# Four-layer graph network on one core per graph: attention outputs turned by halves, last normalisation in three groups

## The diff under test

The first output is copied in two halves by VectorE, and the transposes of its first half stand ahead of the last four-head block of attention products. The first half of the second output is copied by VectorE once the first half of these products is done, and the second half by ScalarE. The scaling of the weights `w3a` stands behind the two divisions. The last normalisation goes by groups of 2, 2 and 4 tiles, each added to `x` for itself, with `wo` spread over both banks of its unit. On TensorE the products `softmax_adj(0)` and `softmax_adj(1)` stand ahead of the transposes, with the others moved one place up; `keep_clock` there goes from 14 to 8 products. VectorE copies feature tile 5 ahead of the first weight tile of the last stage, and 6 and 7 together ahead of the second.

```diff
@@ -38,10 +38,10 @@
 
     LN_ACT = T - 2
     THIRDS, HALVES = [(0, 2), (2, 4), (4, 8)], [(0, 4), (4, 8)]
-    LN_GROUPS = [THIRDS, THIRDS, HALVES, HALVES]
+    LN_GROUPS = [THIRDS, THIRDS, HALVES, THIRDS]
     ACT_ROWS = (3, 4, 5, 6)
     POOL_MASKS = 4
-    WARM = (11, 2, 14, 14, 4, 9, 3)
+    WARM = (11, 2, 14, 8, 4, 9, 3)
     assert D == P and NH == 2 and H == 8 and T == 8 and H3 == 4
 
 
@@ -281,6 +281,9 @@
         pm_used = sem("pm_used")
         weights = sem("weights")
         pv_half = sem("pv_half")
+        pv_bank = sem("pv_bank")
+        tmp_half = sem("tmp_half")
+        wo_part = sem("wo_part")
         tile_used = sem("tile_used")
         f2_part = sem("f2_part")
         rho_small = sem("rho_small")
@@ -472,7 +475,7 @@
             pool.wait_ge(pm_ready, T)
             for j in range(T):
                 nc.gpsimd.tensor_tensor(adjT[:, j, :], adjT[:, j, :], amT[:, :], ALU.subtract).then_inc(d_ready, 1)
-            for g in range(2):
+            for g in range(3):
                 norm(3, g)
 
 
@@ -607,14 +610,8 @@
                     wait_read(act, "score", j, HG * g + h4)
                     nc.scalar.activation(score_tile(n), score_tile(n), ACT.Exp).then_inc(weights, 1)
 
-            for k in range(NH):
-                u = wait_full(act, "pv", 1)
-                c = slice(k * HALF, (k + 1) * HALF)
-                ins = nc.scalar.activation(hT[:, c], u[:, c], ACT.Copy)
-                if k == 0:
-                    ins.then_inc(pv_half, 1)
-                else:
-                    freed(ins, "pv", 1)
+            u = wait_full(act, "pv", 1)
+            freed(nc.scalar.activation(hT[:, HALF:N], u[:, HALF:N], ACT.Copy), "pv", 1)
 
             def exp_adj(j):
                 act.wait_ge(d_ready, j + 1)
@@ -631,8 +628,8 @@
                 freed(nc.scalar.activation(hT[:, k * HALF:(k + 1) * HALF], u[:, 0:HALF], ACT.Copy), "oT", k)
             for j in range(1, 4):
                 exp_adj(j)
-            normalise(3, 0, x)
-            normalise(3, 1, x)
+            for g in range(3):
+                normalise(3, g, x)
             act.wait_ge(turned, 2)
             first_half(hT, "hT", 3)
             second_half(hT, "hT", 3)
@@ -882,6 +879,8 @@
                                      start=(j == 0), stop=(j == T - 1), tile_position=(0, 32 * h4), skip_group_check=True)
                 if k == 1:
                     last.then_inc(tile_used, HG)
+                elif b == len(BLOCKS) - 1:
+                    last.then_inc(pv_bank, 1)
 
 
             pe.wait_ge(stacked, 192)
@@ -913,21 +912,27 @@
             attend(len(BLOCKS) - 2, 1)
             pe.wait_ge(tile_used, T * H - HG)
             pe.sem_inc(full[uses["pv", 0][0]], 1)
+
+            def turn_out(k, g):
+                u = wait_free("oN", k) if g == 0 else U[uses[("oN", k)][0]]
+                for t in range(HT):
+                    n = k * HT + t
+                    last = pe.transpose(u[:, g * HALF + t * P:g * HALF + (t + 1) * P], (tmpT, hT)[g][:, n * P:(n + 1) * P], ident[:, :])
+                if g:
+                    filled(last, "oN", k)
+
+            pe.wait_ge(tmp_half, 1)
+            turn_out(0, 0)
             attend(len(BLOCKS) - 1, 0)
             attend(len(BLOCKS) - 1, 1)
             pe.wait_ge(tile_used, T * H)
             pe.sem_inc(full[uses["pv", 1][0]], 1)
-            for k in range(NH):
-                u = wait_free("oN", k)
-                for g, src in ((0, tmpT), (1, hT)):
-                    if k == 0 and g == 1:
-                        pe.wait_ge(pv_half, 1)
-                    else:
-                        made("pv", g)
-                    for t in range(HT):
-                        n = k * HT + t
-                        last = pe.transpose(u[:, g * HALF + t * P:g * HALF + (t + 1) * P], src[:, n * P:(n + 1) * P], ident[:, :])
-                filled(last, "oN", k)
+            pe.wait_ge(pv_half, 1)
+            turn_out(0, 1)
+            made("pv", 0)
+            turn_out(1, 0)
+            made("pv", 1)
+            turn_out(1, 1)
             for k in range(NH):
                 u = wait_free("oT", k)
                 made("oN", k)
@@ -939,13 +944,17 @@
                 made("oT", k)
                 for t in range(HT):
                     n = k * HT + t
-                    last = pe.matmul(u[:, t * P:(t + 1) * P], hT[:, n * P:(n + 1) * P], wT[:, 4, :], start=True, stop=True)
+                    at = t * P if k else (t // 2) * HALF + (t % 2) * P
+                    last = pe.matmul(u[:, at:at + P], hT[:, n * P:(n + 1) * P], wT[:, 4, :], start=True, stop=True)
+                    if (k, t) == (0, 1):
+                        last.then_inc(wo_part, 1)
                 filled(last, "wo", k)
 
 
             keep_clock(WARM[3])
             def softmax_adj(j):
                 u = wait_free("ca") if j == 0 else U[uses[("ca",)][0]]
+                wait_normalised(pe, 3, j)
                 pe.wait_ge(weights, E0 + j + 1)
                 for k in range(NH):
                     last = pe.matmul(half(u, k), hN[:, j, :], half(ring[:, j, :], k), start=(j == 0), stop=(j == T - 1),
@@ -956,8 +965,9 @@
                 u = wait_free("fts", t)
                 filled(pe.matmul(u[:, 0:H3 * P], hT[:, t * P:(t + 1) * P], fields["w3"], start=True, stop=True), "fts", t)
 
-            features_up(3, "hT", 3, between=lambda: softmax_adj(0))
+            softmax_adj(0)
             softmax_adj(1)
+            features_up(3, "hT", 3, between=lambda: softmax_adj(2))
             half_made(3)
             u = wait_free("f12")
             made("u12")
@@ -972,19 +982,19 @@
             u = wait_free("f2t")
             pe.wait_ge(f2_part, 1)
             filled(pe.transpose(u[0:H3, 0:P], f2p, ident[:, :]), "f2t")
-            softmax_adj(2)
+            softmax_adj(3)
             u = wait_free("f2b")
             made("f2t")
             filled(pe.matmul(u[:, 0:H3], f2top.to_broadcast([H3, P]), ident[0:H3, 0:H3], start=True, stop=True), "f2b")
             features(2)
-            softmax_adj(3)
+            softmax_adj(4)
             u = wait_free("rho")
             pe.wait_ge(rho_clipped, 1)
             filled(pe.transpose(u[0:H3 * T, 0:P], rhoN[:, :, :].rearrange("p h t -> p (h t)"), ident[:, :]), "rho")
-            for j in range(4, T):
+            for j in range(5, T):
                 softmax_adj(j)
-                if j < 6:
-                    features(j - 1)
+                if j < 7:
+                    features(j - 2)
             for t in range(5, T):
                 features(t)
 
@@ -1297,8 +1307,10 @@
             pm_done(T - 1)
 
             u = wait_full(dve, "pv", 0)
-            freed(V.tensor_copy(tmpT[:, :], u[:, :]), "pv", 0)
-            V.tensor_tensor(w3a.rearrange("p (h n) -> p h n", h=H3), w3, oma.unsqueeze(2).to_broadcast([P, H3, P]), ALU.mult).then_inc(w3a_ready, 1)
+            V.tensor_copy(tmpT[:, 0:HALF], u[:, 0:HALF]).then_inc(tmp_half, 1)
+            freed(V.tensor_copy(tmpT[:, HALF:N], u[:, HALF:N]), "pv", 0)
+            dve.wait_ge(pv_bank, 1)
+            V.tensor_copy(hT[:, 0:HALF], U[uses["pv", 1][0]][:, 0:HALF]).then_inc(pv_half, 1)
             for k in range(NH):
                 u = wait_full(dve, "oN", k)
                 o4 = u[:, :].rearrange("p (g t h d) -> p g t h d", g=2, t=HT, h=4)
@@ -1308,14 +1320,35 @@
                                           o4[:, g, :, :, 0:HD], rden[:, g, :, :].unsqueeze(3).to_broadcast([P, HT, 4, HD]), ALU.mult)
                 own_freed(ins, "oN", k)
 
+            V.tensor_tensor(w3a.rearrange("p (h n) -> p h n", h=H3), w3, oma.unsqueeze(2).to_broadcast([P, H3, P]), ALU.mult).then_inc(w3a_ready, 1)
             V.tensor_scalar(fields["b3"], fields["b3"], 1.0, None, ALU.add).then_inc(b3_ready, 1)
 
-            def add_wo(k):
-                u = wait_full(dve, "wo", k)
-                c = slice(k * HT, (k + 1) * HT)
-                own_freed(V.tensor_tensor(x[:, c, :], x[:, c, :], half_nodes(u), ALU.add), "wo", k)
-
-            layer_norm(3, x, ready=add_wo)
+            def add_wo(g):
+                a, b = THIRDS[g]
+                key = ("wo", a // HT)
+                if g == 0:
+                    dve.wait_ge(wo_part, 1)
+                    u = U[uses[key][0]]
+                else:
+                    u = wait_full(dve, *key)
+                s = slice(HALF, HALF + 2 * P) if g == 1 else slice(0, (b - a) * P)
+                ins = V.tensor_tensor(x[:, a:b, :], x[:, a:b, :], u[:, s].rearrange("p (t d) -> p t d", t=b - a), ALU.add)
+                if g == 0:
+                    own(ins)
+                else:
+                    own_freed(ins, *key)
+
+            add_wo(0)
+            statistics(3, 0, x)
+            add_wo(1)
+            coefficients(3, 0)
+            statistics(3, 1, x)
+            add_wo(2)
+            coefficients(3, 1)
+            statistics(3, 2, x)
+            coefficients(3, 2)
+            last_tiles(3, x)
+
             def features(t):
```

(4 more changed lines are left out.)

## The computation

```python
h = jnp.maximum(_layernorm(x), 0.0); x = x + L0(h, adj)   # ((1+eps) h + adj h) -> two-layer MLP
h = jnp.maximum(_layernorm(x), 0.0); x = x + L1(h, adj)   # normalised adjacency, one linear layer
h = jnp.maximum(_layernorm(x), 0.0); x = x + L2(h, adj)
#   L2: scores = q k / sqrt(16) + edge_bias, masked; softmax
#       out = einsum('bhij,bhjd->bhid', attn, v) -> (b, n, D); return out @ W_o.T
h = jnp.maximum(_layernorm(x), 0.0); x = x + L3(h, adj)
#   L3, per head: fts = h @ W;  f1 = fts @ w1 + b1;  f2 = fts @ w2 + b2
#       logits = f1[:, :, None] + f2[:, None, :]
#       coefs = a * softmax(leaky_relu(logits) + bias_mat) + (1 - a) * softmax(adj)
#       elu(coefs @ fts + bias + h);  mean over the heads
```

## The kernel as it stood

| | |
|---|---|
| measured, three runs | 315.6 us, 314.73 us, 331.01 us |
| profiled execution, its own time | 314.75 us |
| span of its slowest core (core 1) | 312.9 us (all cores 309.6 to 312.9) |
| busy over the span | TensorE 284.5 us (91%), VectorE 259.5 (83%), ScalarE 224.9 (72%), GpSimd 125.2 (40%) |
| busy from 204 to 210 us | TensorE 3.93 us of 6, VectorE 5.28, ScalarE 3.31, GpSimd 6.00 |
| busy from 210 to 216 us | TensorE 5.27 us of 6, VectorE 4.27, ScalarE 4.03, GpSimd 1.24 |
| busy from 216 to 224 us | TensorE 7.60 us of 8, VectorE 2.55, ScalarE 6.02, GpSimd 4.74 |
| busy from 224 to 242 us | TensorE 18.00 us of 18, VectorE 8.32, ScalarE 13.61, GpSimd 6.49 |
| mean granted TensorE clock, core 1 | 0.990 (1.00 in each stretch from 196 to 242 us, 0.98 from 242 to 313 us) |

### One profiled run, no edit

How to read it: one execution, slowest core, us unless ns; L and a number is a source line. 1 busy time by engine, 2 the same in 40 slices (tenths; PEclk the granted TensorE clock), 3 DMA queues, 4 the chain that set the end, 5 groups by cost and what they waited for, 6 DMA issues and landing times.

```text
span 312.9 us, 4352 instructions; the slowest of 8 cores (309.6 to 312.9 us)
## 1 busy us (share of the span) xinstructions
PE 284.5 (91%) x1594; PEld 157.7 (50%) x1594; DVE 259.5 (83%) x426; ACT 224.9 (72%) x272; POOL 125.2 (40%) x67
## 2 busy tenths in 40 slices
PE   6899999889989899798998899969999999999992
PEld 6356547624433344621111111138544689999992
DVE  1726799887999999999999999985344878999985
ACT  1675758649878887688888888856769566979612
POOL 1591399400000000699998889992840000000000
PEclk9799999999999999999999999999999999999998
DMA  6999500005999100000000000000004100000001
GB/s 171 315 324 346 181 0 2 1 1 201 127 126 128 23 4 0 3 2 0 0 0 4 0 0 3 0 0 2 0 23 189 60 0 2 1 2 0 2 0 67
DMA packets 6872, 18.09 MB, mean 58 GB/s; under 512 B 802, under 2 KB 1346, under 8 KB 6850
## 3 DMA queue, kind: packets, MB, share of 16 engines
q1 hardware_dynamic: 6852, 17.83, 22.1%
HBM read 15.70 MB, written 2.13 MB: 57 GB/s over the span
## 4 chain that ended last, share of the span: by engine, by line
DVE 42%; PE 41%; issue 11%; POOL 2%; DMA 2%; ACT 1%; DVEq 0%; POOLq 0%
PE U L1002 18%; DVE ring L1292 11%; DVE ring L1231 7%; DVE U L1239 6%; PE U L732 5%; DVE adjN L1292 5%; PE U L951 4%; DVE stat L1115 3%; PE U L709 3%; PE U L957 2%; DMA xin<-x_tiles 2%; PE U L998 2%; POOL stat L422 2%; DVE st L1048 1%; ACT hN L492 1%
## 5 line engine op out<-in xcount | busy, mean ns | idle before, releaser
L1002 PEld LDWEIGHTS U<-stacks,ring 128*128 128x128 f32 x512 | 57.6, 192 | 2.2 <-DVE stacks L1321 1.2
L1002 PE MATMUL U<-stacks,ring 128*128 128x129 f32 x512 | 57.8, 275 | 0.4 <-DVE stacks L1321 0.4
L441 POOL TENSOR_SCALAR m<-adjT 128x1024 f32<-128x1024 f32 x8 | 29.1, 3634 | 68.5 <-DVE mneg L1249 67.3
L1292 DVE SCALAR_TENSOR_TENSOR ring<-pm,col,U 128x1024 f32<-128x1024 f32 x44 | 53.0, 1277 | 0.0
L608 ACT ACTIVATE ring<-ring 128x1024 f32<-128x1024 f32 x44 | 46.5, 1057 | 6.5 <-DVE ring L1292 1.2
L497 ACT ACTIVATE ring<-U 128x1024 bf16<-128x1024 f32 x48 | 45.4, 1030 | 7.9 <-DVE mx L1229 5.6
L709 PE MATMUL U<-stacks 97*128 97x512 bf16 x128 | 38.7, 384 | 8.7 <-DVE ring L1292 5.5
L864 PE MATMUL U<-adjN,misc 128*128 128x512 bf16 x128 | 35.8, 379 | 3.8 <-DVE mx L1239 3.0
L732 PE MATMUL U<-adjT,hN 128*128 128x512 f32 x64 | 31.4, 626 | 3.0 <-ACT hN L492 2.9
L709 PEld LDWEIGHTS U<-stacks 97*128 97x128 bf16 x128 | 7.3, 97 | 48.3 <-DVE ring L1292 30.5
L1231 DVE TENSOR_TENSOR ring<-ring 128x1536 bf16<-128x1536 bf16 (+2 forms) x40 | 29.6, 755 | 2.0 <-ACT ring L497 1.4
(11 more groups left out here) (181 smaller groups left out, 455.8 us busy)
## 6 DMA issues: line engine op xcount, KB each, us to landing
adjT<-adj_cols SPq DMA_DIRECT2D x8, 512.0 KB, 10.7
adjN<-adj_rows SPq DMA_DIRECT2D x8, 512.0 KB, 18.0
stacks<-scratch_qk_parts SPq DMA_DIRECT2D x12, 256.0 KB, 14.1
scratch_qk_parts<-misc SPq DMA_DIRECT2D x2, 768.0 KB, 4.6
misc<-scratch_rho SPq DMA_DIRECT2D x3, 512.0 KB, 5.6
late_sb<-late SPq DMA_DIRECT2D x1, 900.0 KB, 21.0
xin<-x_tiles SPq DMA_DIRECT2D x2, 256.0 KB, 6.2
tmpT<-scratch_rho SPq DMA_DIRECT2D x1, 512.0 KB, 7.3
```

The lines of the kernel that those rows point to most:

```text
L441: nc.gpsimd.tensor_scalar(m0[:, :], adjT[:, j, :], 0.0, MASKED, ALU.is_equal, ALU.mult).then_inc(m0_ready, 1)
L1002: return pe.matmul(acc_of(h, t), ring[:, j, t * P:(t + 1) * P], vals[:, j, h, :], start=(j == 0 and t in (0, 3, 6)), stop=(j == T - 1), sk ...
L1292: ins = V.scalar_tensor_tensor(score_tile(n), pm[:, bass.ds(sign[h] + (j % 2) * 2 * N, N)], wabs[:, h:h + 1], u[:, :], ALU.mult, ALU.add)
```

## Measured

The kernel now needs 0.86% less time.

The changed kernel takes 313.46 us (median of 15 runs) against 315.77 us before (15 runs). The ratio is 0.9914, with a 95% interval of 0.9892 to 0.9935: faster by 0.9%. This ratio leaves out the executions that took 323.8 us or more (one before, three after); without them the medians are 315.74 and 313.29 us. The profiled execution took 313.26 us, its slowest core (core 1) 311.5 us.

The account below looks back on a forecast made before the run. TensorE was taken to bound the kernel from about 217 us on. Of 2.4 us gained at f12 only 0.7 pass there, but closed holes let the weighted sums start 2.3 us sooner: 315.2 - 2.3 = 312.9 us, range 311.2 to 315.0.

Parts of the forecast that it names:

- Attention outputs by halves: Second attention output: VectorE turns one half during the last four products, which start 0.35 us later; first turned bank full 0.4 us sooner.
- The weight scaling: Scaling of w3a on VectorE: 0.7 us behind GpSimd's subtractions instead of 2.74 beside them, within the wait for the output product.
- First addition 0.8 us sooner: Last normalisation: first residual addition starts near 212.1 us instead of 212.92 and covers two tiles instead of four.
- powers 1.8 us sooner: Last normalisation: sum, statistics and their GpSimd power of 1.04 us end about 1.8 us sooner.
- TensorE begins 1.7 us sooner: First softmax product: ScalarE's exponentials end near 215.2 us, so TensorE begins near 215.6 instead of 217.31, 1.7 us sooner.
- Two softmax products first: TensorE before f12: two products put first cover waits of some 0.7 us; with the 1.7 us earlier start, 2.4 us together.
- Only 0.7 us of it passes f12: From f12 on: f12 and ScalarE's work behind it, up to the copy of ca, come only about 0.7 us sooner.
- 0.9 us had been forecast: Ahead of the base products: TensorE's hole is about 0.9 us.
- The hole ahead of the sums: Before the weighted sums: the 0.38 us hole and the last feature tile's late eviction go; sums start 2.3 us sooner, near 244.1.
- The end at 312.9 us: End of the kernel: everything behind the weighted sums unchanged, so 315.2 - 2.3 = 312.9 us.
- The strongest way to the other side: Dense stretch behind fewer fillers: TensorE's clock falls to 1.2 GHz, 4 us at half speed, 317 us; no separate chance given.

## Afterwards

### Why the prediction was right

The names used here: f12 are the products that form f1 and f2; ca is the PSUM unit that gathers the softmax(adj) products, and the base products follow ScalarE's copy of it; all times are counted from the end of VectorE's last score operation, and are medians of eight cores.

The main cause: TensorE starts on the first normalised tile 1.71 us sooner, does two softmax(adj) products where it used to wait for the later tiles, and VectorE empties the last feature tiles in time. So the weighted sums, behind which TensorE never rests again, start 2.16 us sooner (39.96 us instead of 42.12, on all eight cores), and the rest runs as before (66.5 us before, 66.4 after). Medians moved by 2.31 us, from 315.77 to 313.46. The 2.16 us have two parts. The f12 products start 0.80 us sooner, of which ScalarE's chain behind them passes on 0.67 us to its copy of ca. And the stretch from that copy to the weighted sums shrank by 1.49 us, from 6.25 to 4.76.

Point by point:

- *Attention outputs by halves: 0.4 us at the first turned bank.* Measured 0.34 us. The last attention products started 0.33 us later behind four transposes, where 0.35 was forecast, and the half copies on two engines more than paid for it. These copies and the moved weight scaling were not undone by themselves; their share is read from the traces.
- *The weight scaling needs 0.7 us once GpSimd is done, and fits into a wait.* It took 0.69 us instead of 2.74, and the addition behind it still waited 0.20 us for the output product.
- *First addition 0.8 us sooner; powers 1.8 us sooner; TensorE begins 1.7 us sooner, held by ScalarE's exponentials.* Measured 0.78, 1.88 and 1.71 us. Of the 0.78 us, 0.34 come from the earlier turned bank and 0.44 from waiting for two output products instead of four. With two groups put back everything from the first product to the sums came 1.32 us later. The power on two columns took 0.73 us, not the 1.04 of four columns that the sum used; it hardly counted, because the coefficients were ready at 10.42 us and ScalarE was busy with its exponentials until 10.69.
- *Two softmax products first cover 0.7 us of waits.* TensorE did three products and eight transposes from its first product to f12 without a hole, 6.10 us, where before two products and the transposes took 5.19 us. A softmax product takes 1.72 us from its start to the next one's, so the waits covered are 5.19 + 1.72 - 6.10 = 0.81 us. Together with the earlier start this is 0.80 + 1.72 = 2.52 us of TensorE's work, against 2.4 forecast. With the old order put back, the sums came 1.78 us later on the cores whose clock held. What the forecast did not say is that this order and the three groups belong together. With three groups but the old order, TensorE took 7.01 us from its first transpose to f12 for work of 6.10 - 1.72 = 4.38 us: it lost 2.63 us to tiles that were not yet normalised, and f12 came at 18.34 us, later than the 18.18 before. With two groups, as before, only 0.81 us are there to be covered, less than the product of 1.72 us that moves ahead: the new order alone made f12 0.86 us later.
- *Only 0.7 us of it passes f12.* The f12 products started 0.80 us sooner and the copy of ca 0.67. That was the step that kept the forecast from being too large. From f12 to the copy of ca it takes 17.7 to 17.8 us in every kernel at full clock, with six or with five softmax products behind f12. Up to the first values that ScalarE gets (6.6 us before, 6.7 after) this goes through TensorE and VectorE in both orders; behind that ScalarE is busy with eight exponentials of the masks (the penalties), two scaled tiles (rho) and the copy itself, with no wait above 0.9 us. TensorE's spare work ends in a wait of 0.53 us for that copy; 0.9 us had been forecast.
- *The hole ahead of the sums (TensorE's wait of 0.38 us for VectorE's copy of the last feature tile) and the late copy of that tile go.* Both went. This is the larger part of the gain, and it needs two edits at once. Distance from ca to the sums: 6.25 us before; 5.71 with the new feature copies but the old order; 6.03 with the new order but the old copies; 4.76 with both. With the old copies the last feature product waits 1.42 us for VectorE to empty the unit of tile 5. With the old order TensorE is still busy with features when the copy of ca is done: in the kernel before the copy ended at 36.87 us and the base products started at 38.14, without a wait.
- *The end at 312.9 us.* The drop of 2.3 us was right, while the base was taken as 315.2 us, from the two lower of three times; over fifteen runs it was 315.77. Nearly all of the 0.56 us between 312.9 and 313.46 is that.

The gain is not a sum of parts. Undone one at a time, the order costs 1.78 us (on the cores whose clock held), the third group 1.32, the feature copies 1.27 and the six fillers 0.84, together 5.2 us against a gain of 2.16. Alone in the kernel before, the new feature copies gave 0.54 us and the new order lost 0.77: it delays f12 by 0.86 us and ScalarE's copy of ca by 0.98, and gets back 0.21 us behind it while the feature copies come late. With the new copies as well, but neither the third group nor the half copies, the sums would start near 36.85 + 4.76 = 41.6 us; this is an estimate from the two kernels' rows, and was not run. It is no better than the new copies alone (41.58).

The strongest way to the other side that was named, TensorE's clock falling to 1.2 GHz behind fewer fillers, did not happen in the changed kernel: the granted clock was 1.00 on all cores from 208 to 246 us. It is near, though. With the transposes put first again, but eight fillers kept, TensorE waited 0.31 and 1.10 us for normalised tiles right behind the fillers, and on five of eight cores the clock was granted at 0.50 for about 3.4 us. One softmax product took 3.24 us instead of 1.89, and f12 and the sums came 0.83 us later than on the other three cores. So with eight fillers and three groups it was the order that decided, in these executions, whether the clock held. The length of a single wait did not: with two groups put back, the products in front and eight fillers, TensorE stood still for 1.57 us in one piece behind the fillers, and the granted clock stayed at 1.00 on all cores. The kernel before, with 14 fillers, transposes first and two groups, read 1.00 too. Whether 14 fillers would hold the clock with the transposes first and three groups was not tried.

The Trainium skill, in "TensorE: Matmul & The Clock Gate", section "A second HAM failure mode: psum-queue depth-cycling", tells of a kernel in which short idle times between groups of products made the clock change between its two levels. The trace with the transposes first agrees in kind: the granted clock reads 1.00 or 0.50 where a stretch lies within one level, and it fell after such short waits.

### What to carry to other kernels

Before you add up savings, lay down which engine sets each handover: here TensorE was 2.52 us of work ahead at f12, but with the last feature tiles copied as before only 0.89 us of it reached the weighted sums, because ScalarE's chain and the emptying of a PSUM unit set the rest. When an in-order engine gets ahead, ask which copy on another engine must move with it; between ca and the weighted sums the order and the copies were worth 1.49 us together, and 0.21 and 0.54 us apart. When a step is cut into smaller groups so that it starts sooner, ask also what the engine behind it will do while it waits for the later groups. And where the start of a stretch scatters between cores, count from an event just ahead of the change: differences of 0.1 us then show in single executions, while totals differ by more than that.

### What was unexpected about the hardware

- The same instruction sequence on eight cores, with the same 1.10 us wait, lost the clock on five cores and kept it on three, in one execution. Such a kernel can't be judged on one core, and the slowest core sets the time.
- VectorE's multiplication with both inputs in SBUF took 2.74 us beside GpSimd's subtractions and 0.69 us once they had ended, while VectorE's copy of the same width out of PSUM took 0.69 us beside them (205.28 us on core 1, with GpSimd busy until 210.96). The Trainium skill, in "SBUF — State Buffer", section "Who interferes with whom", says that a VectorE instruction with two SBUF inputs contends with a GpSimd instruction that reads SBUF, and that one with at most one SBUF input outside the two-port modes does not. The trace agrees in both halves.
- GpSimd's power took 0.73 us on 128x2 elements and 1.04 us on 128x4.
